# A fused attention and ternary FFN layer on eight cores: wider attention steps, another product order in the last group, and outer differences on VectorE

### Which function is being tuned?

```python
xn = _layernorm(x)                        # x: 2 x 8192 x 2048, fp32
q, k, v = xn @ Wq.T, xn @ Wk.T, xn @ Wv.T # 16 heads of 128
scores = einsum('bshd,bsgd->bshg', q, k) / sqrt(128)
out = einsum('bshg,bsgd->bshd', softmax(scores), v)
s = out @ Wo.T                            # attention over the heads of one token
hidden = sigmoid(xn @ Q(w1).T) * (xn @ Q(w2).T)
g = silu(hidden @ Q(w3).T)                # Q(w): clip(round(w / (mean|w| + 1e-8)), -1, 1)
return x + s * g
```

### What does the change do?

- `PBANK_D`, `LBLK_D`, `RBLK_D` are pairs: the first for three sub-steps of a group (the first two products changed places), the second for the last of four, which uses right block 1 first, then 3, then 0. Snapshots and combinations of the last stage follow, as do TensorE's waits. SP reloads blocks in the order 1, 3, 0 behind products 0, 1 and 2 of the last sub-step, where it was 0, 1, 3 behind products 0, 1 and 3.
- Attention sets start at 0, 7, 16 and 25 of a frame of 35 slots. Normalization at a+4, transposes a+7, copy `tt` a+8, product a+11, copy out a+12.
- Lefts of gate, up and o units: casts in slots 4 and 5 of the unit before (were 1 and 3), VectorE's part in 6 to 10 (ternary, was 4 to 9) or 5 to 8 (o, was 3 to 9). The loads stand later by as much. The q, k and v lefts stay.
- `a3` and `ec` in other slots at about the same pace; scale of the gate two slots later; the last 11 `ec` two slots later.
- The normalization of a set is one operation with a broadcast instead of four.
- The outer differences `he` are done by VectorE, in the same slot and with the same waits; the stores stay on GpSimd.
- In the last stage `ml` and `xa` come two slots after `ca` instead of one, and for the fifth form `ca` comes two slots late instead of one.

```diff
-LBLK_D = (0, 1, 5, 2, 4, 6, 3)
-RBLK_D = (0, 1, 6, 3, 5, 2, 4)
-PBANK_D = (0, 1, 3, 2, 0, 2, 4)
+LBLK_D = ((1, 0, 5, 2, 4, 6, 3), (1, 2, 0, 5, 4, 6, 3))
+RBLK_D = ((1, 0, 6, 3, 5, 2, 4), (1, 3, 0, 6, 5, 2, 4))
+PBANK_D = ((1, 0, 3, 2, 0, 2, 4), (1, 2, 0, 3, 0, 2, 4))
...
-SET_SLOTS = 9
+FRAME = (0, 7, 16, 25)
+FRAME_SLOTS = 35
...
-            a = (1, 2) if single else (1, 3)
+            a = (1, 2) if single else ((1, 3) if units[ui][0] in "qkv" else (4, 5))
             act[z + a[0]].append(("cast", pi, 0))
             act[z + a[1]].append(("cast", pi, 1))
             if dstep:
-                b = (2, 3, 4, 5) if single else (3, 5, 7, 9)
+                b = (2, 3, 4, 5) if single else ((3, 5, 7, 9) if units[ui][0] in "qkv" else (5, 6, 7, 8))
                 for k in range(4):
                     dve[z + b[k]].append(("sum", pi, k))
             else:
-                b = (4, 4, 6, 7, 9)
+                b = (6, 7, 8, 9, 10)
...
-            at = z0 + 5 + 4 * k
+            at = z0 + 28 * (k // 7) + (0, 7, 12, 13, 20, 21, 26)[k % 7]
...
-        self.gam3_at = z0 + 4 * 44 + 3
-        e0 = self.gam3_at + 18
+        self.gam3_at = z0 + 28 * 6 + 10
+        e0 = z0 + 28 * 7
         for k in range(44):
-            at = e0 + 23 * k // 2 if k < NPRE else 7 * self.o0 + 14 * ((k - NPRE) // 2) + 9 + 2 * ((k - NPRE) % 2)
+            at = e0 + 35 * (k // 3) + (0, 12, 26)[k % 3]
+            if k >= NPRE:
+                at = 7 * self.o0 + 14 * ((k - NPRE) // 2) + 11 + 2 * ((k - NPRE) % 2)
...
-        A0 = 7 * self.gv0 + 12
-        for i in range(64):
-            a = A0 + SET_SLOTS * i
+        A0 = 7 * self.gv0 + 16
+        sets = [A0 + FRAME_SLOTS * (i // 4) + FRAME[i % 4] for i in range(64)]
+        for i, a in enumerate(sets):
             pe[a].append(("S", i))
             dve[a + 1].append(("mx", i))
             act[a + 2].append(("ex", i))
-            dve[a + 3].append(("nm", i))
-            pe[a + 5].append(("T", i))
-            dve[a + 6].append(("tv", i))
-            pe[a + 7].append(("AV", i))
-            act[a + 8].append(("ao", i))
+            dve[a + 4].append(("nm", i))
+            pe[a + 7].append(("T", i))
+            dve[a + 8].append(("tv", i))
+            pe[a + 11].append(("AV", i))
+            act[a + 12].append(("ao", i))
...
-                act[m + 9].append(("gt", n))
+                act[m + 11].append(("gt", n))
...
-                pool[m + 7].append(("he", n))
+                dve[m + 7].append(("he", n))
...
-                late = 1 if s == 4 else 0
+                late = 2 if s == 4 else 0
...
-                        dve[m + a + late].append(("ca", n, c))
-                        act[m + a + late].append(("si", n, c))
-                        dve[min(m + a + late + 1, end)].append(("ml", n, c))
-                        pool[min(m + a + late + 1, end)].append(("xa", n, c))
+                        dve[min(m + a + late, end)].append(("ca", n, c))
+                        act[min(m + a + late, end)].append(("si", n, c))
+                        dve[min(m + a + late + 2, end)].append(("ml", n, c))
+                        pool[min(m + a + late + 2, end)].append(("xa", n, c))
...
-            sp.append((7 * n3 + 1, ("rl", k, 0)))
-            sp.append((7 * n3 + 2, ("rl", k, 1)))
-            sp.append((7 * n3 + 4, ("rl", k, 3)))
+            sp.append((7 * n3 + 1, ("rl", k, 1)))
+            sp.append((7 * n3 + 2, ("rl", k, 3)))
+            sp.append((7 * n3 + 3, ("rl", k, 0)))
...
-                    for g in range(4):
-                        m_ = e.tensor_scalar(out=eb[:, g, :], in0=eb[:, g, :], scalar1=rr[:, g:g + 1], scalar2=None,
-                                             op0=Alu.mult)
-                    m_.then_inc(s_nm, 1)
+                    e.tensor_tensor(out=eb[:], in0=eb[:], in1=rr[:].unsqueeze(2).broadcast_to([128, 4, 128]),
+                                    op=Alu.mult).then_inc(s_nm, 1)
...
+                elif what == "he":
+                    n = task[1]
+                    u = kidx[n]
+                    h4, hx = cbh[n % 2], hxa if u < 42 else hxb
+                    e.wait_ge(s_hv, 4 * u + 4)
+                    if u == 42:
+                        e.wait_ge(s_av, 64)
+                    elif u > 0:
+                        e.wait_ge(s_hst[(u - 1) % 2], 32 * ((u - 1) // 2 + 1))
+                    e.tensor_tensor(out=hx[:, 2, :], in0=h4[:, 2, :], in1=h4[:, 3, :], op=Alu.subtract).then_inc(s_he, 1)
...
+            first, second = ((2, 1) if j == 3 else (1, 3)) if kind == "d" else (0, 2)
```

More of the change, by code:

```diff
@@ L180, in fill @@
                     pool[a + 4].append(("kg", i // 4 + 1, 1))
-                    pool[a + 6].append(("vl", i // 4 + 1))
-                pool[a + 8].append(("aost", i // 4))
+                    pool[a + 8].append(("vl", i // 4 + 1))
+                pool[a + 12].append(("aost", i // 4))
             elif i % 4 == 1 and i < 60:
                 pool[a + 1].append(("kl", i // 4 + 1, 0))
-        self.att_end = A0 + SET_SLOTS * 63 + 8
+        self.att_end = sets[63] + 12
         pool[7 * self.gv0].append(("kl", 0, 0))
@@ L191, in fill @@
         pool[7 * self.gv0 + 8].append(("kg", 0, 1))
-        i3 = (self.gam3_at - A0) // SET_SLOTS
-        at = A0 + SET_SLOTS * i3 + 8
-        self.gam3_set = i3 + 1
+        i3 = min(i for i in range(64) if sets[i] + 8 >= self.gam3_at)
+        at = sets[i3] + 8
+        self.gam3_set = i3
         dve[at].append(("gam", 1))
@@ L714, in product @@
             m = 7 * n + pos
-            if pos == 0 and n > 0:
-                e.wait_ge(s_snap, 3 * n)
-            elif pos == 1 and n > 0:
+            last_of_four = kind == "d" and j == 3
+            bank_no = PBANK_D[j == 3][pos] if kind == "d" else PBANK[pos]
+            if bank_no == 0 and pos < 4:
+                if n > 0:
+                    e.wait_ge(s_snap, 3 * n)
+            elif bank_no == 1 and n > 0:
                 e.wait_ge(s_cc, 5 * n - 4)
-            elif pos == 2 and n > 0:
-                e.wait_ge(s_cc, 5 * n - 3 if kind == "d" else 5 * n - 2)
-            elif pos == 3 and n > 0:
-                e.wait_ge(s_cc, 5 * n - 2 if kind == "d" else 5 * n - 3)
+            elif bank_no == 2 and pos < 4 and n > 0:
+                e.wait_ge(s_cc, 5 * n - 2)
+            elif bank_no == 3 and n > 0:
+                e.wait_ge(s_cc, 5 * n - 3)
             elif pos == 4:
-                e.wait_ge(s_snap, 3 * n + 1)
+                e.wait_ge(s_snap, 3 * n + (2 if last_of_four else 1))
             elif pos == 5:
-                e.wait_ge(s_snap, 3 * n + 2)
+                e.wait_ge(s_snap, 3 * n + (1 if last_of_four else 2))
             elif pos == 6 and n > 0:
@@ L745, in product @@
                         e.wait_ge(s_en, 4 * s + 4)
-                bank_no, nk = PBANK_D[pos], 11
+                nk = 11
             else:
@@ L776, in product @@
                 if kind == "d":
-                    lt = left[:, i, LBLK_D[pos], :]
-                    rt = right(s, RBLK_D[pos])[:, i, :]
+                    lt = left[:, i, LBLK_D[j == 3][pos], :]
+                    rt = right(s, RBLK_D[j == 3][pos])[:, i, :]
                 elif kind == "o":
@@ L949, in combine @@
             oc = [HSLOT[c] for c in range(4)] if kind in "gu" else range(4)
-            if pos == 1:
+            four = kind == "d" and j == 3
+            if pos == (2 if four else 1):
                 if n >= 2 and kind in "qkvo" and subs[n - 2][0] in "qkvo":
@@ L973, in combine @@
                         e.wait_ge(s_xa, ob_of[n - 2, 2] + 1)
-                e.wait_ge(s_p, 7 * n + 2)
-                e.wait_ge(s_snap, 3 * n + 1)
+                e.wait_ge(s_p, 7 * n + pos + 1)
+                e.wait_ge(s_snap, 3 * n + (2 if four else 1))
                 e.tensor_tensor(out=out[:, oc[0], :], in0=sn[0][:], in1=bank[1][:], op=Alu.add).then_inc(s_cc, 1)
@@ L1074, in vector_program @@
                     e.tensor_tensor(out=hc, in0=thb[:, 4 * s + HSLOT[c], :], in1=hc, op=Alu.mult).then_inc(s_hv, 1)
+                elif what == "he":
[8 more added lines that the diff above has]
+                    e.tensor_tensor(out=hx[:, 2, :], in0=h4[:, 2, :], in1=h4[:, 3, :], op=Alu.subtract).then_inc(s_he, 1)
+                    e.wait_ge(s_he, 4 * u + 1)
+                    e.tensor_tensor(out=h4[:, 3, :], in0=h4[:, 3, :], in1=h4[:, 0, :], op=Alu.subtract).then_inc(s_he, 1)
+                    e.wait_ge(s_he, 4 * u + 2)
+                    e.tensor_tensor(out=hx[:, 1, :], in0=h4[:, 2, :], in1=h4[:, 3, :], op=Alu.subtract).then_inc(s_he, 1)
+                    e.wait_ge(s_he, 4 * u + 3)
+                    e.tensor_tensor(out=hx[:, 0, :], in0=hx[:, 1, :], in1=h4[:, 1, :], op=Alu.subtract).then_inc(s_he, 1)
                 elif what == "el":
@@ L1131, in vector_program @@
                         e.wait_ge(s_rl[3], 16 * (k + 1))
-                        e.wait_ge(s_p, 7 * n3 + 3 if k else 7 * n3)
+                        e.wait_ge(s_p, 7 * n3 + 4 if k else 7 * n3)
```

(8 more changed lines are left out.)

22 lines of the change are left out of this document (3 added, 19 removed).

### What did one profiled run look like?

One profiled execution on the slowest core, in us unless ns is written; L12 is line 12 of the kernel. 1 busy time (PEld: TensorE's weight loads), 2 busy tenths in 40 slices (PEclk: granted clock), 3 DMA queues, 4 the chain that ended last, 5 costly groups with the idle time before them and its releaser, 6 DMA issues.

```text
span 3032.0 us, 39120 instructions; the slowest of 8 cores (2991.6 to 3032.0 us)
## 1 busy us (share of the span) xinstructions
PE 2580.2 (85%) x11888; PEld 1147.4 (38%) x11888; DVE 1758.1 (58%) x2589; ACT 1290.2 (43%) x1915; POOL 853.1 (28%) x776
## 2 busy tenths in 40 slices
PE   4668999999898898888988888888968799799777
PEld 1223444444344344433433333434423343343233
DVE  5764343444455545767778666767666536435666
ACT  4314555565566575544554444555422211011112
POOL 4320011111133323342333333322411102334534
PEclk7889999999999999999999998999989999899899
DMA  8438999997577666566665666666667557546785
GB/s 141 97 124 259 325 313 318 305 321 251 177 245 247 234 226 215 180 193 182 182 200 179 179 179 190 188 174 189 210 199 204 180 168 220 176 143 215 212 240 159
DMA packets 164508, 632.25 MB, mean 209 GB/s; under 512 B 15568, under 2 KB 71504, under 8 KB 117712
## 3 DMA queue, kind: packets, MB, share of 16 engines
q1 hardware_dynamic: 111248, 453.36, 46.5%
q0 software_dynamic: 53056, 176.38, 21.5%
HBM read 503.66 MB, written 134.41 MB: 210 GB/s over the span
## 4 chain that ended last, share of the span: by engine, by line
PE 39%; DMA 20%; DVE 16%; issue 14%; ACT 6%; POOL 3%; DVEq 1%; SPq 1%; ACTq 0%; POOLq 0%
PE bank L785 36%; DMA wf<-w 5%; DMA wf<-wk 4%; DMA rb<-d_h 3%; ACT lbi L1209 2%; DMA wf<-wq 2%; DMA wf<-wv 2%; DVE lb L937 1%; DVE lb L910 1%; DVE rb L1149 1%; POOL xx L687 1%; DVE lb L931 1%; DVE we L1096 1%; DVE we L1100 1%; DVE sn L982 1%
## 5 line engine op out<-in xcount | busy, mean ns | idle before, releaser
L785 PE MATMUL bank<-xr,lb 128*128 128x512 f16 x7616 | 1757.6, 391 | 101.5 <-DVE lb L937 56.2
L785 PEld LDWEIGHTS bank<-xr,lb 128*128 128x128 bf16 x7616 | 753.2, 100 | 1022.1 <-issue 222.1
L785 PE MATMUL bank<-rb,l 128*128 128x512 f16 x2024 | 468.5, 394 | 67.5 <-DVE rb L1149 31.8
L1217 ACT COPY sn<-bank 128x512 f32<-128x512 f32 x180 | 105.2, 584 | 524.3 <-PE bank L785 519.5
L785 PEld LDWEIGHTS bank<-rb,l 128*128 128x128 fp8e4 x2024 | 202.1, 101 | 332.1 <-issue 113.9
L982 DVE TENSOR_TENSOR sn<-sn,bank 128x512 f32<-128x512 f32 x180 | 123.2, 684 | 290.4 <-ACT sn L1227 289.6
L785 PE MATMUL bank<-aop,lb 128*128 128x512 bf16 x896 | 206.7, 393 | 53.5 <-ACT sn L1227 36.9
L1222 ACT COPY sn<-bank 128x512 f32<-128x512 f32 x180 | 105.1, 584 | 303.7 <-PE bank L785 303.7
L1209 ACT ACTIVATE lbi<-wf,sml 128x2048 int16<-128x2048 f32 x88 | 176.5, 2006 | 28.6 <-DMA wf<-w 28.6
L1227 ACT COPY sn<-bank 128x512 f32<-128x512 f32 x180 | 104.8, 582 | 181.5 <-PE bank L785 181.2
L687 POOL TENSOR_TENSOR xx<-xx,ys 128x512 f32<-128x512 f32 x64 | 109.6, 1712 | 237.4 <-DVE ys L1168 235.9
(11 more groups left out here) (124 smaller groups left out, 3010.5 us busy)
## 6 DMA issues: line engine op xcount, KB each, us to landing
wf<-w SPq DMA_DIRECT2D x176, 1024.0 KB, 6.2
ab<-w SPq DMA_DIRECT2D x88, 1024.0 KB, 12.7
rb<-d_h SPq DMA_DIRECT2D x25, 1408.0 KB, 13.6
d_w3p<-we POOLq DMA_DIRECT2D x44, 784.0 KB, 6.6
l<-d_w3p SPq DMA_DIRECT2D x28, 1232.0 KB, 8.1
wf<-wq SPq DMA_DIRECT2D x24, 1024.0 KB, 9.8
d_h<-cbh POOLq DMA_DIRECT2D x44, 512.0 KB, 4.6
wf<-wk SPq DMA_DIRECT2D x16, 1024.0 KB, 13.6
```

Source lines behind the costliest of these rows:

```text
L785: m_ = e.matmul(out=bank[bank_no][:], lhsT=lt, rhs=rt, start=(i == 0 and pos not in (4, 5)), stop=(i == nk - 1), skip_group_check=True)
L1217: e.copy(out=sn[0][:], in_=bank[0][:]).then_inc(s_snap, 1)
```

### How fast was the old version?

| | us |
|---|---|
| median of 3 runs | 3034.32 |
| lowest and highest run | 3028.06, 3229.77 |
| profiled execution, its own time | 3033.51 |
| its span on core 1, the slowest (8 cores: 2991.6 to 3032.0) | 3032.0 |

### What was expected?

TensorE's waits, not capacity, were taken to bound the long gate and up stage. Terms -112 - 20 - 8 - 28 = -168 us from 3033.5 gave 2866 us, range 2785 to 2940 (all lower ends 2766, all upper 3020).

### What happened to the run time?

The kernel now needs 5.0% less time.

The changed kernel takes 2878.69 us in the median of 3 runs (2878.42 to 2885.81); the ratio to the kernel before is 0.9504, 95% interval 0.9464 to 0.9545. That is 156 us less, where 168 were forecast. The sum held; its terms did not all.

What follows compares the result with a forecast made beforehand.

Steps and rivals of the forecast that it cites:

- Wide steps, -112: Gate and up stage: wider distances between attention steps remove 72% of 156.2 us of TensorE waits, between -39 and -156.
- What is late next: Gate and up stage: casts on ScalarE delay clip and normalization, transposes wait some 3 us in 8 cases, or 25 us.
- the first rival: Gate and up stage: VectorE takes the place of the wait, stage 1344 us, time 2938 us; chance 0.19.
- Clock, -20: Gate and up stage: fewer gaps raise the granted clock from 0.95 to 0.97, -20 us, between 0 and -34.
- Differences on VectorE, 0: Up sub-steps: differences add 74 us, normalization gives 21 and less GpSimd blocking at least 25; VectorE about 936 us, cost nothing.
- VectorE's rival: Gate and up stage: VectorE can't be fuller than 72% and sets the stage at 1344 us, time 2938; chance 0.19.
- The rule on the shared port: Long stage: GpSimd's 32 remaining key copies block the differences on VectorE, up to 64 us more; sum unchanged unless VectorE fills.
- The single buffer: Up sub-steps: differences wait for the earlier store, some 6 us against 12 us of slots; value 0, up to +10.
- o, -8: The o stage: third snapshot goes ahead of the cast of w3, a little over 1 us per round, between +10 and -28.
- Last stage, -28: Last stage: new reload order gains 4 us at each of 6 boundaries, -24, plus another -4; between +5 and -50.
- the loads' bytes set the end: Last stage: the change may do nothing there, 2894 us, inside the forecast's range, without a chance of its own.
- another -4: Last stage: block sums two slots later, so ScalarE holds no snapshot behind GpSimd's sum, and a shorter end: -4 us.

Runs made afterwards that it cites:

- narrow_steps: Changed kernel with the steps inside an attention set as before (normalization a+3, transposes a+5, copy a+6, last product a+7), frame of 35 slots kept: 3076.85 us.
- before_with_wide_steps: Kernel before with only the frame of 35 slots and the wide distances of the attention steps: 2920.53 us, ratio 0.9676.
- he_on_gpsimd: Changed kernel with the outer differences back on GpSimd: 2938.33 us, ratio 0.9578.
- x_tasks_later: Changed kernel with SP's last-stage tasks that store out and load the next x and s 2 to 4 slots later: 2857.64 us, ratio 0.9459.
- ml_plus_one: Changed kernel with ml and xa of the last stage one slot later, as before, instead of two: 2868.24 us, ratio 0.9487.
- swap_in_first_and_ml_plus_one: Changed kernel with last-stage ml and xa one slot later, and sub-steps j = 1 and 2 back to first products 0, 1: 2865.42 us, ratio 0.9464.
- changed_again: The changed kernel run once more, unaltered, as yardstick of the first group: 2921.78 us, where the kernel before took 3068.7 on that chip.

### Why was the prediction right or wrong?

- **Wide steps, -112:** right, in mechanism and size, for the waits named: 156.2 to 44.8 us, 44 forecast. `narrow_steps` and `before_with_wide_steps` show it from both sides. Not foreseen in the sum: snapshot waits of 7.3 us over the cores became 34.6 (L1229 and L1224), so the idle time fell by 100 us, not by the 111 of the two waits. What is late next was named as the transposes behind a clip; the copies of banks 0 and 2 came beside them. Such waits were half of the sign named for the first rival, but VectorE is 71% busy and not over 74%.
- **Clock, -20:** mis-sized. The busy time of the same products fell by 41 us, twice the term and outside its end of -34; over the eight cores it fell by 40 us, and by 35 with the wide steps alone. The granted clock came to 0.98, as in the dense stretch, where I had assumed 0.97. This and the snapshot waits nearly cancel: -141.5 us on the slowest cores for a forecast of -132.
- **Differences on VectorE, 0:** mis-sized too, a term put at nothing that is worth some 25 us by `he_on_gpsimd`. I had VectorE go from 908 to 936 us; it went from 899 to 892 (from 786 us to the first `aop` product). The four new groups are 71.7 us (17.7 + 18.3 + 17.9 + 17.8), the 74 that I had. But the normalization gave back 13.6 us (65.3 to 51.7, where -21 was forecast: one operation has a mean of 807 ns, not 684), and other operations some 65, where I had taken 25 from the two lines that I had read: the sums of `we` and `lb` alone are worth 46 us (167.5 to 137.9 and 136.4 to 120.5, sums of eight and four groups of the long stage). That is why VectorE's rival did not come. The sign depends on the place: with narrow steps the same edit costs 11 us, with wide ones it gains. That VectorE's work ahead of the copy `tt` is what costs there fits the wait (97.9 to 104.3 us), but is argued and not shown.
- **The rule on the shared port.** The Trainium skill, page "SBUF — State Buffer", section "Who interferes with whom", says that a VectorE operation with two inputs in SBUF and a GpSimd one that reads SBUF exclude one another, and that one with a single SBUF input outside the two-port modes does not contend. The traces agree with both halves: 946 and 689 ns for the one kind with and without GpSimd's differences, 685 and 685 for the other. A scale of a 128x4 tile, with one tensor as input, is slowed as well (means of 291 and 206 ns); whether it runs in such a mode no run shows. I had used the rule against the change (key copies that block the differences) and not for it. The row that I gave for it was the wrong one: L1059 has one tensor as input, and L1074 is the product of two, with a median of 418 ns and up to 2259.
- **The single buffer:** 3 late ends, 6.8 us, 4.1 at most, and no wait of TensorE that names it. As forecast, though the 4.6 us read in the earlier trace rows belong to the first of the two stores, `cbh`; the one from `hxa` lands after 5.7 us in the median.
- **o, -8:** -8.6 on the slowest cores, but -18 over the eight, twice the term. The snapshot wait fell from 40.4 to 28.0 us over the cores, and about half of the gain hangs on the later casts of the lefts. The step named the cast of w3 ahead of the snapshot, which no run moved alone.
- **Last stage, -28:** the step that failed. On the slowest core it gave 5 us, over the eight cores it lost 3. The step said that the boundary's end is set by one difference and half a load, and that 4 us per boundary go. The difference did go (32.3 to 7.2 us), but what lay behind it was the landing of the loads (11.1 to 34.5), which I had written down myself as a rival ("the loads' bytes set the end", 2894 us) and given no chance of its own. Block 3 is even asked for two products sooner (behind product 1, where it was 3), not one as the step says, and still the end did not move. `x_tasks_later` shows that part of it is the place in SP's queue, not the bytes: the same loads, asked for sooner, give 16 us. The "another -4" for the later block sums had the wrong sign: `ml_plus_one` takes them back and gains 8 to 11 us.
- The sum came out 13 us from the result because misses stood against each other. On the slowest cores the clock gave 21 us more than its term, the waits of the long stage 12 less and the last stage 23 less. That these nearly cancel is luck: a time that comes out is no proof of its parts.

`x_tasks_later` and `swap_in_first_and_ml_plus_one` are the fastest versions here (0.9459 and 0.9464 against the changed kernel's 0.951). Whether their gains add was not tried.

### What carries over to other kernels?

Price a removed wait by what ends next, and look for it in the same rows: here the boundary was 43.4 us before and 41.7 after, with another name. Read a small effect over all cores, not on the slowest: the slowest cores had 55.0 to 33.2 us for it. And when work moves from GpSimd to VectorE, look at every VectorE line with two SBUF inputs for a mean far over its median: what these give back can equal what is added, but it helps only where VectorE is not itself what TensorE waits for.

### What did the runs show of the hardware that was not expected?

With 172 differences of 128x512 moved from GpSimd to VectorE and nothing else changed (`he_on_gpsimd` against `changed_again`, one chip), VectorE did 72 us more of work and was busy 16 us less over the eight cores: operations that were not touched gave back some 88 us. Among them are small ones. On core 1 with the differences on GpSimd and core 2 without, the scale of a 128x4 tile had a mean of 291 and 206 ns, at a median of 171 in both, and the sums of 128x512 16-bit tiles 565 to 758 and 419 to 425. And the granted clock moved with the idle time by more than I had allowed: with 177 us idle in the long stage it was 0.95, with 77 us 0.98, and in `narrow_steps`, with 180 us, 0.94 to 0.95.
